# Scores of a job's m moved behind the fifth product of the next job, and ScalarE's read of that product moved ahead of the next high part

## The chip, the cores and the metric

The kernel runs on one NeuronCore of one Trainium2 chip. The metric is the device time of one execution in microseconds (us), median of the runs. A profiled execution gives a span, from the first instruction to the last, and the executions of this kernel lie close together: 2496.1 to 2499.34 us.

## The reference

The input is `x` with 128 graphs of 64 nodes and 768 features, and a 0/1 adjacency matrix of 64 x 64 for each graph. After a layer norm and a ReLU come two layers of graph attention, and the input is added at the end:

```
h = max(layernorm(x), 0)
for l in range(2):
    m_left  = einsum('bsh,oh->bso', h, W_left[l])
    m_right = einsum('bsh,oh->bso', h, W_right[l])
    u_left  = einsum('bih,bjh->bij', h, m_left)  / sqrt(768)
    u_right = einsum('bih,bjh->bij', h, m_right) / sqrt(768)
    u = u_left * triu(adj) + u_right * triu(adj, 1)^T
    e = exp(u) * adj
    attention = e / (sum(e, axis=2) + 1e-10)
    h = relu(layer_norm(attention @ (h @ W_lin[l]^T + b_lin[l])))
return x + h
```

## The kernel before

**Units and jobs.** A unit is eight graphs in one layer, so there are 2 x 16 = 32 units, counted n = 0 to 31; units 0 to 15 are layer 0 and 16 to 31 are layer 1. In each unit the matrices m (left and right) are made in three jobs i = 0, 1, 2 and h_lin (called v) in two jobs j = 0, 1. Every job is one block product done with seven products of half-size blocks, p1 to p7, in place of eight. All operands are split in a high and a low half-precision part, and each block product is three matmuls. A product of an m job is 18 matmuls of 256 columns, one of a v job 9 of 384.

**What a product's bank goes through.** The bank of PSUM called `ps_a` takes p1, p6, p5 and p3 of a job one on top of the other, and between them its running sum is read: after p1 by `t1`, after p6 by `u2`, after p5 by `u4`, all three on ScalarE (ACT in the rows) into the three slots of the tile `stage`, and after p3 directly into the last block. So `p5` may not start before `u2` has read the sum of p1 and p6. VectorE (DVE) adds p2 to slot 0 (`c11`), p4 to slot 1 (`c21`) and p7 to slot 2 (`c22`). Then each of the four blocks of m, named 11, 22, 12 and 21, is split: `m_high` on ScalarE writes the high part, `m_low` on VectorE the low part. `stage` has one copy, so job i + 1 may fill a slot only when `m_low` of job i has read it. The three lines that matter here (ScalarE's `u2` at L671, TensorE's `m_p5` at L1310, TensorE's `scores` at L1357) wait as follows:

```
# u2(n, par, i), i > 0: slot 1 free, p6 there
act.wait_ge(s_m_lo, m_count(3 * n + i - 1, 21))
act.wait_ge(s_p[6], 5 * n + i + 1)
# m_p5(n, par, i)
pe.wait_ge(s_u2, 3 * n + i + 1)
# scores(n, par, i)
pe.wait_ge(s_m_lo, 4 * (3 * n + i) + 4)
# m_high(n, par, i, 11): m_hi has one copy too
wait(act, s_s, job)
```

`M_ORDER` is 11, 22, 12, 21, so the fourth block of a job that VectorE finishes is 21, and `4 * (3 * n + i) + 4` and `m_count(3 * n + i, 21)` are the same count of the same semaphore.

**Scores.** `scores(n, par, i)` multiplies the m of job i (48 small matmuls of 64 columns, high and low parts) into `ps_s`. Those of job 0 and 1 stand among the products of the next job; those of job 2 stand among the v job and are followed by the mask (`masked`, L992), the exponential and, on VectorE behind them, `v_u4` (L952), for which TensorE's `v_p3` waits.

**Order.** Every engine runs a list that is written by hand, one `unit` function each, and all waits are semaphores. SyncE's queue (SP) issues the loads, stores and the transposing transfers that bring pieces of the next unit's h (a `ring` of three slots, filled by `h_hi` on ScalarE and `h_lo` on GpSimd) into TensorE's operand layout. In layer 0 the next unit's rows also pass `x_stats` and `x_shift` (L885 to L896) on VectorE before ScalarE can do their ReLU (`relu`, L640). On VectorE the order at the second pair of rows is `x_stats`, `m_low(n, par, 2, 11)`, `x_shift`, `c22(n, par, 2)`. Units 0, 15 and 16 also prepare weights (`chunk`): ScalarE, GpSimd and VectorE split them between the steps above. TensorE also does the context product (attention times v) of the unit before in four parts.

Of the kernel before, what the change touches and what calls it, by code (L numbers as in the profile page):

```python
# [41 lines left out]
def build(nc, x, adj_rows, adj_pairs, w_chunks, b_lin, ln_a, ln_b, out):  # L42
# [13 lines left out]
    with ExitStack() as ctx:  # L56
# [561 lines left out]
        def _(act):  # L618
# [27 lines left out]
            def h_hi(r, i):  # L646
                first = r < 2
                if first:

                    before = {9: 4, 10: 5, 11: 6, 12: 7, 13: 9, 14: 10, 15: 11}.get(2 * i + r)  # L650
                    if before is not None:
                        act.wait_ge(s_op[before // 2], 32)
                elif i >= RING:
                    act.wait_ge(s_op[i - RING], 16 * (r + 1))
                else:
                    act.wait_ge(s_op[(S1, S4, S3)[i]], 16 * r)
                if i in (A11, A12, A21, A22):
                    act.wait_ge(s_relu, 2 * r + (1 if i in (A11, A12) else 2))
                else:
                    act.wait_ge(s_sum, sum_count(r, i))  # L660
                nc.scalar.activation(piece_ring(r, i)[:, 0, :], piece_at(pair_rows(r), i), ACT.Copy).then_inc(s_hi, 1)  # L661
# [17 lines left out]
            def u4(n, par, i):  # L679
                if i == 0:  # L680
                    wait(act, s_v_lo, v_count(n - 1, 1, 22) if has_before(n) else 0)
                else:
                    act.wait_ge(s_m_lo, m_count(3 * n + i - 1, 22))
                act.wait_ge(s_p[5], 5 * n + i + 1)
                nc.scalar.activation(stage[:, 2, :], ps_a[:, (par + i) % 2, :], ACT.Copy, scale=INV).then_inc(s_u4, 1)

            def m_high(n, par, i, c):
                job = 3 * n + i
                if c == 11:

                    wait(act, s_s, job)
                    act.wait_ge(s_c11, job + 1)
                elif c == 22:
                    act.wait_ge(s_c22, job + 1)
                elif c == 21:
                    act.wait_ge(s_c21, job + 1)
                if c == 12:
                    act.wait_ge(s_p[3], 5 * n + i + 1)
                    nc.scalar.activation(m_at(m_hi, 12), m_part(ps_a[:, (par + i) % 2, :]), ACT.Copy, scale=INV
                                         ).then_inc(s_m_hi, 1)  # L700
                else:
                    nc.scalar.activation(m_at(m_hi, c), m_part(stage[:, slot_of(c), :]), ACT.Copy).then_inc(s_m_hi, 1)  # L702
# [25 lines left out]
            def unit(n, layer, par):  # L728
                before, prep, nl, r = has_before(n), has_next(n), next_layer(n, layer), 2 * (n + 1)

                def chunk(slot):
                    at = chunk_at(n, slot)
                    if at:
                        weight_hi(*at)

                place["pair"] = 0
                t1(n, par, 0)
                if before:
                    v_high(n - 1, 1, 22)
                chunk(0)  # L740
                chunk(1)
                if before:
                    v_high(n - 1, 1, 12)
                m_high(n, par, 0, 11)
                chunk(2)
                chunk(3)
                if before:
                    v_high(n - 1, 1, 21)
                u2(n, par, 0)
                chunk(5)  # L750
                if prep:
                    relu(r, 0, nl)
                    relu(r, 1, nl)
                u4(n, par, 0)
                m_high(n, par, 0, 22)
                chunk(6)
                if prep:
                    h_hi(r, A11)
                t1(n, par, 1)
                chunk(7)  # L760
                chunk(8)
                if prep:
                    h_hi(r, A12)
                m_high(n, par, 0, 12)
                chunk(9)
                if prep:
                    h_hi(r, A21)
                    h_hi(r, A22)
                m_high(n, par, 0, 21)
                chunk(10)  # L770
                chunk(11)
                u2(n, par, 1)
                chunk(12)
                chunk(13)
                if prep:
                    h_hi(r, S2)
                m_high(n, par, 1, 11)
                u4(n, par, 1)
                m_high(n, par, 1, 22)
                chunk(14)  # L780
                if prep:
                    h_hi(r, S3)
                t1(n, par, 2)
                if prep:
                    h_hi(r, S1)
                chunk(15)
                chunk(16)
                m_high(n, par, 1, 12)
                chunk(17)
                if prep:  # L790
                    h_hi(r, S4)
                m_high(n, par, 1, 21)
                chunk(18)
                u2(n, par, 2)
                place["pair"] = 1
                m_high(n, par, 2, 11)
                chunk(19)
                u4(n, par, 2)
                if prep:
                    relu(r + 1, 0, nl)  # L800
                    relu(r + 1, 1, nl)
                m_high(n, par, 2, 22)
                chunk(21)
                if prep:
                    h_hi(r + 1, A11)
                    h_hi(r + 1, A12)
                m_high(n, par, 2, 12)
                chunk(22)
                if prep:
                    h_hi(r + 1, A21)  # L810
                v_high(n, 0, 11)
                if prep:
                    h_hi(r + 1, A22)
                m_high(n, par, 2, 21)
                chunk(25)
                chunk(26)
                softmax(n)
                if prep:
                    h_hi(r + 1, S2)
                v_high(n, 0, 22)  # L820
                chunk(29)
                if prep:
                    h_hi(r + 1, S3)
                v_high(n, 0, 12)
                chunk(30)
                if prep:
                    h_hi(r + 1, S1)
                v_high(n, 1, 11)
                if prep:
                    h_hi(r + 1, S4)  # L830
                v_high(n, 0, 21)
                chunk(33)
                chunk(34)
# [20 lines left out]
            n = UNITS - 1  # L854
# [385 lines left out]
        def _(pe):  # L1240
# [62 lines left out]
            def m_p7(n, par, i):  # L1303
                if i < 2:
                    wait(pe, s_v21, 2 * n - 1 + i)
                else:
                    pe.wait_ge(s_c21, 3 * n + 1)
                m_passes(n, par, i, 7)
# [96 lines left out]
            def unit(n, layer, par):  # L1405
                before, bpar = has_before(n), 1 - par
                m_p1(n, par, 0)
                if before:
                    v_p3(n - 1, bpar, 1)
                m_p2(n, par, 0)  # L1410
                if before:
                    v_p4(n - 1, bpar, 1)
                m_p6(n, par, 0)
                m_p7(n, par, 0)
                next_context(n, 0)
                m_p5(n, par, 0)
                m_p1(n, par, 1)
                next_context(n, 1)
                m_p3(n, par, 0)
                m_p2(n, par, 1)  # L1420
                m_p4(n, par, 0)
                next_context(n, 2)
                m_p6(n, par, 1)
                m_p7(n, par, 1)
                scores(n, par, 0)
                m_p5(n, par, 1)
                m_p1(n, par, 2)
                next_context(n, 3)
                m_p3(n, par, 1)
                m_p2(n, par, 2)  # L1430
                m_p4(n, par, 1)
                m_p6(n, par, 2)
                m_p7(n, par, 2)
                scores(n, par, 1)
                m_p5(n, par, 2)
                v_p1(n, par, 0)
                m_p3(n, par, 2)
                v_p2(n, par, 0)
                m_p4(n, par, 2)
                v_p6(n, par, 0)  # L1440
                v_p7(n, par, 0)
                scores(n, par, 2)
                v_p5(n, par, 0)
                v_p1(n, par, 1)
                v_p3(n, par, 0)
                v_p2(n, par, 1)
                v_p4(n, par, 0)
                sums(n)
                v_p6(n, par, 1)
                v_p7(n, par, 1)  # L1450
                v_p5(n, par, 1)
# [58 lines left out]
```

## Time and profile before

| what | value |
|---|---|
| median of 3 runs | 2498.75 us (2496.1 to 2499.34) |
| profiled execution | 2498.91 us, of it span 2497.2 us |
| mean granted clock of TensorE | 0.975 of full speed |
| busy share: TensorE, VectorE, GpSimd, ScalarE | 92%, 72%, 41%, 37% |
| chain that ended last, by engine | TensorE 54%, VectorE 26%, issue 6%, GpSimd 4%, ScalarE 4%, transfers 3% |

The busy share says which engine has most work, the chain says whose work followed whose. Idle time of an engine is listed with the instruction that ended the wait of the one that follows. In a row, the idle time before an instruction and the line that released it stand in brackets at its end.

### The profile page before, as it was taken

The page shows a single profiled execution, that of the slowest core. Times are in us where ns is not written, and L with a number is a line of the kernel's source. Part 1 is how long each engine was busy: PE and PEld are TensorE (multiplying, and loading weights), DVE is VectorE, ACT ScalarE, POOL GpSimd, SP SyncE. Part 2 cuts the span into 40 slices and gives each one's busy share as a digit, 9 for nine tenths or more (in the row PEclk, how much of TensorE's full clock was granted, in tenths as well). Part 3 has the DMA queues.
Part 4 walks back from the last instruction along what each step waited for, and adds up shares of the span by engine and source line. Part 5 has one row for each costly group of instructions (what it writes and reads, how often), then busy time and mean ns, then how long its engine had stood idle before and what let it go on. Part 6 is the DMA issues. An engine that isn't in the chain of part 4 may idle for free.

```text
span 2497.2 us, 53384 instructions
## 1 busy us (share of the span) xinstructions
PE 2300.2 (92%) x21568; PEld 1806.8 (72%) x21568; DVE 1787.6 (72%) x3290; ACT 934.5 (37%) x1737; POOL 1020.7 (41%) x1060
## 2 busy tenths in 40 slices
PE   2699999999999999999686999999999999999996
PEld 1577777877777787777564877777787777778774
DVE  5577777777777777777675777767777776777776
ACT  3433343334333433434433334343433334343331
POOL 4643444344334434443554334334433433443320
PEclk9799999999999999999888999999999999999998
DMA  7233443443434343344443444445544454444521
GB/s 202 64 74 85 104 103 83 101 103 74 91 98 103 90 99 99 78 94 103 108 108 96 126 123 102 110 114 115 118 125 121 106 106 114 115 117 125 121 77 58
DMA packets 471191, 259.10 MB, mean 104 GB/s; under 512 B 416416, under 2 KB 420512, under 8 KB 470944
## 3 DMA queue, kind: packets, MB, share of 16 engines
q1 hardware_dynamic: 470944, 255.68, 42.3%
q8 instruction: 170, 2.79, 0.5%
q14 instruction: 77, 0.63, 0.1%
HBM read 104.60 MB, written 50.33 MB: 62 GB/s over the span
## 4 chain that ended last, share of the span: by engine, by line
PE 54%; DVE 26%; issue 6%; POOL 4%; ACT 4%; DMA 3%; SPq 1%; DVEq 0%; ACTq 0%; POOLq 0%
PE ps_a L1263 6%; PE ps_a L1261 6%; PE ps_a L1259 6%; PE ps_a L1273 3%; PE ps_a L1277 3%; PE ps_a L1275 3%; DVE m_lo L923 3%; DVE c_bn L1029 3%; PE ps_b L1263 3%; PE ps_b L1261 3%; PE ps_b L1259 3%; DVE z L1062 2%; DVE z L1049 2%; PE ps_b L1277 2%; PE ps_b L1273 2%
## 5 line engine op out<-in xcount | busy, mean ns | idle before, releaser
L497 POOL TENSOR_TENSOR ring<-xr,ring 128x384 f16<-128x384 f32 x496 | 484.8, 990 | 679.8 <-ACT ring L661 679.7
L1259 PE MATMUL ps_a<-hop,w_hi 128*128 128x256 f16 x2304 | 637.9, 277 | 63.1 <-DVE w_lo L864 44.0
L1261 PE MATMUL ps_a<-hop,w_hi 128*128 128x256 f16 x2304 | 637.8, 277 | 0.0
L1263 PE MATMUL ps_a<-hop,w_lo 128*128 128x256 f16 x2304 | 637.5, 277 | 0.0
L923 DVE TENSOR_TENSOR m_lo<-stage,m_hi 128x512 f16<-128x512 f32 x288 | 246.8, 857 | 158.0 <-ACT m_hi L702 158.0
L702 ACT ACTIVATE m_hi<-stage 128x512 f16<-128x512 f32 x288 | 180.7, 628 | 419.6 <-DVE stage L914 260.2
L1259 PE MATMUL ps_b<-hop,w_hi 128*128 128x256 f16 x1152 | 314.1, 273 | 0.0
L1261 PE MATMUL ps_b<-hop,w_hi 128*128 128x256 f16 x1152 | 314.0, 273 | 0.0
L1263 PE MATMUL ps_b<-hop,w_lo 128*128 128x256 f16 x1152 | 314.0, 273 | 0.0
L1259 PEld LDWEIGHTS ps_a<-hop,w_hi 128*128 128x128 f16 x2304 | 228.9, 99 | 109.9 <-issue 35.5
L661 ACT ACTIVATE ring<-xr 128x384 f16<-128x384 f32 x500 | 253.0, 512 | 86.7 <-DMA hop<-ring 86.4
L1273 PE MATMUL ps_a<-wv_hi,hop 128*128 128x384 f16 x768 | 252.3, 328 | 30.8 <-DVE stage L952 23.8
L1261 PEld LDWEIGHTS ps_a<-hop,w_hi 128*128 128x128 f16 x2304 | 228.8, 99 | 39.2 <-issue 0.5
L1277 PE MATMUL ps_a<-wv_hi,hop 128*128 128x384 f16 x768 | 252.2, 328 | 0.0
L1275 PE MATMUL ps_a<-wv_lo,hop 128*128 128x384 f16 x768 | 252.0, 328 | 0.0
L1263 PEld LDWEIGHTS ps_a<-hop,w_lo 128*128 128x128 f16 x2304 | 228.9, 99 | 29.6
L1370 PE MATMUL ps_s<-hop,m_hi 128*128 128x64 f16 x1536 | 148.7, 195 | 78.1 <-DVE m_lo L923 77.9
L525 POOL TENSOR_TENSOR mask<-mask,tri 128x512 f32<-128x512 f32 x32 | 40.7, 1271 | 432.2 <-DMA mask<-adj_rows 432.2
L1370 PEld LDWEIGHTS ps_s<-hop,m_hi 128*128 128x128 f16 x1536 | 137.6, 99 | 93.5 <-DVE m_lo L923 92.2
L1062 DVE SCALAR_TENSOR_TENSOR z<-z,c_scale,b_bc 128x768 f32<-128x768 f32 x128 | 149.4, 1167 | 14.3
L1029 DVE BATCH_NORM_STATS2 c_bn<-ps_c 128x6 f32<-128x384 f32 x252 | 128.5, 551 | 41.3 <-PE ps_c L1389 39.3
L1259 PE MATMUL ps_d<-hop,w_hi 128*128 128x256 f16 x576 | 158.1, 274 | 0.0
(168 smaller groups left out, 5153.7 us busy)
## 6 DMA issues: line engine op xcount, KB each, us to landing
h_rows<-z SPq DMA_DIRECT2D x64, 384.0 KB, 3.1
xr<-h_rows SPq DMA_DIRECT2D x64, 384.0 KB, 3.9
res<-x_rows SPq DMA_DIRECT2D x64, 384.0 KB, 4.4
out<-z SPq DMA_DIRECT2D x64, 384.0 KB, 3.4
xr<-x_rows SPq DMA_DIRECT2D x62, 384.0 KB, 3.9
mask<-adj_rows SPq DMA_DIRECT2D x32, 256.0 KB, 2.7
hop<-ring SPq DMA_TRANSPOSE x505, 2.8
res<-w_chunks SPq DMA_DIRECT2D x14, 384.0 KB, 4.4
```

What stands on the lines that cost most here:

```text
L497: nc.gpsimd.tensor_tensor(to[:, 1, :], piece_at(pair_rows(r), i), to[:, 0, :], ALU.subtract).then_inc(s_lo, 1)
L661: nc.scalar.activation(piece_ring(r, i)[:, 0, :], piece_at(pair_rows(r), i), ACT.Copy).then_inc(s_hi, 1)
L923: nc.vector.tensor_tensor(m_at(m_lo, c), m_part(stage[:, slot_of(c), :]), m_at(m_hi, c), ALU.subtract).then_inc(s_m_lo, 1)
L1029: nc.vector.bn_stats(c_bn[:, i % 2, h, :], banks[:, h, 0:HALF]).then_inc(s_c_bn, 1)
L1062: nc.vector.scalar_tensor_tensor(z[:, i % 2, :], z[:, i % 2, :], c_scale[:, i:i + 1], b_bc[:], ALU.mult, ALU.add).then_inc(s_z2, 1)
L1259: nc.tensor.matmul(to, w_hi[:, w, k, at], h[:, k, :], start=(fresh and oo == 0 and k == 0), stop=False, skip_group_check=True)
L1261: nc.tensor.matmul(to, w_hi[:, w, k, at], h[:, HK + k, :], start=False, stop=False, skip_group_check=True)
L1263: ins = nc.tensor.matmul(to, w_lo[:, w, k, at], h[:, k, :], start=False, stop=(k == HK - 1), skip_group_check=True)
L1273: nc.tensor.matmul(to, h[:, k, at], wv_hi[:, w, k, :], start=(fresh and k == 0), stop=False, skip_group_check=True)
L1275: nc.tensor.matmul(to, h[:, k, at], wv_lo[:, w, k, :], start=False, stop=False, skip_group_check=True)
L1277: ins = nc.tensor.matmul(to, h[:, HK + k, at], wv_hi[:, w, k, :], start=False, stop=(k == HK - 1), skip_group_check=True)
L1370: nc.tensor.matmul(to, hi, h[:, o % HK, at], start=(o == 0 and blk == 0 and q == 0), stop=False, skip_group_check=True)
```

## The change

Two moves in TensorE's list and two in ScalarE's; no instruction is added or removed, and the other three lists are the same.

```diff
@@ scalar
                     h_hi(r, S2)
+                u4(n, par, 1)
                 m_high(n, par, 1, 11)
-                u4(n, par, 1)
                 m_high(n, par, 1, 22)
...
                 u2(n, par, 2)
                 place["pair"] = 1
+                u4(n, par, 2)
                 m_high(n, par, 2, 11)
                 chunk(19)
-                u4(n, par, 2)
                 if prep:
                     relu(r + 1, 0, nl)
@@ tensor
                 m_p7(n, par, 1)
+                m_p5(n, par, 1)
                 scores(n, par, 0)
-                m_p5(n, par, 1)
                 m_p1(n, par, 2)
...
                 m_p7(n, par, 2)
+                m_p5(n, par, 2)
                 scores(n, par, 1)
-                m_p5(n, par, 2)
                 v_p1(n, par, 0)
```

On TensorE, in unit 1 from the end of p7 of job 1 on, the list before reads as follows (`ps_b` is p7's bank, `ps_s` the scores, `ps_a` the bank of p5 and then of p1 of job 2; left out are the rest of the 48 and 18 matmuls):

```order
L1263 MATMUL ps_b<-hop,w_lo 128x256
L1370 MATMUL ps_s<-hop,m_hi 128x64 [waits um_done,m_lo_done]
L1372 MATMUL ps_s<-hop,m_hi 128x64
L1374 MATMUL ps_s<-hop,m_lo 128x64
...
L1259 MATMUL ps_a<-hop,w_hi 128x256 [waits m_u2_read]
...
L1259 MATMUL ps_a<-hop,w_hi 128x256 [waits m_lo_done]
```

At the same place of the changed kernel:

```order
L1263 MATMUL ps_b<-hop,w_lo 128x256
L1259 MATMUL ps_a<-hop,w_hi 128x256 [waits m_u2_read]
...
L1370 MATMUL ps_s<-hop,m_hi 128x64 [waits um_done,m_lo_done]
L1372 MATMUL ps_s<-hop,m_hi 128x64
L1374 MATMUL ps_s<-hop,m_lo 128x64
...
L1259 MATMUL ps_a<-hop,w_hi 128x256 [waits m_lo_done]
```

What stood first after p7 was a wait on `m_lo_done`; now it is a wait on `m_u2_read`, the semaphore of `u2`.

On ScalarE, in unit 1 from `u2` of job 2 on (L677 is `u2`, L702 `m_high` of blocks 11, 22 and 21, L685 `u4`, L640 the ReLU of the next unit's second pair of rows), before:

```order
L677 ACTIVATE stage<-ps_a 128x512 [waits p6_done,m_lo_done]
L702 ACTIVATE m_hi<-stage 128x8x64 [waits m_c11_done,scores_done]
L685 ACTIVATE stage<-ps_a 128x512 [waits p5_done,m_lo_done]
L640 ACTIVATE xr<-xr,x_bias,x_scale 128x768 [waits x_bias_done] x2
L702 ACTIVATE m_hi<-stage 128x8x64 [waits m_c22_done]
```

and in the changed kernel:

```order
L677 ACTIVATE stage<-ps_a 128x512 [waits p6_done,m_lo_done]
L685 ACTIVATE stage<-ps_a 128x512 [waits p5_done,m_lo_done]
L702 ACTIVATE m_hi<-stage 128x8x64 [waits m_c11_done,scores_done]
L640 ACTIVATE xr<-xr,x_bias,x_scale 128x768 [waits x_bias_done] x2
L702 ACTIVATE m_hi<-stage 128x8x64 [waits m_c22_done]
```

The read of p5 and the high part of block 11, which waits for the scores, have changed places, here and in the same way at job 1.

## Rows read from the trace of the kernel before

**Rows 1.** Windows of both steady stretches, per engine: start:end, length, busy (instructions); granted clock, DMA.
```profile
143.60:1225.00 1081.40, 1045.98 (x9911) 825.35 (x9908) 796.39 (x1617) 413.56 (x771) 455.15 (x490) 1.00 0.41 94
1365.00:2440.00 1075.00, 1044.99 (x9954) 829.52 (x9953) 790.20 (x1340) 399.45 (x758) 413.89 (x415) 1.00 0.47 114
```

**Rows 2.** Waits of TensorE, 160 to 1190 us, then 1400 to 2440 us: total, times, longest.
```profile
PE ps_s L1370 <- DVE m_lo L923: 7.6, 15, 0.6
...
PE ps_s L1370 <- DVE m_lo L923: 22.3, 14, 1.6
```

**Rows 3.** Timeline of TensorE, unit 10 of layer 0: first matmul of a pass, start, us.
```profile
833.94 0.20 PE L1370 MATMUL ps_s<-hop,m_hi 128*128 128x64 f16 x1 [0.53 <-DVE m_lo L923]
835.35 0.27 PE L1259 MATMUL ps_a<-hop,w_hi 128*128 128x256 f16 x1
837.32 0.27 PE L1259 MATMUL ps_a<-hop,w_hi 128*128 128x256 f16 x1
...
850.08 0.19 PE L1370 MATMUL ps_s<-hop,m_hi 128*128 128x64 f16 x1
...
863.49 0.20 PE L1370 MATMUL ps_s<-hop,m_hi 128*128 128x64 f16 x1
```

**Rows 4.** Timeline of TensorE, a unit of layer 1: first matmuls of scores 0 and 1.
```profile
1987.31 0.20 PE L1370 MATMUL ps_s<-hop,m_hi 128*128 128x64 f16 x1 [1.59 <-DVE m_lo L923]
...
2003.45 0.19 PE L1370 MATMUL ps_s<-hop,m_hi 128*128 128x64 f16 x1
```

**Rows 5.** Timeline of ScalarE, same unit of layer 1.
```profile
1987.29 0.60 ACT L677 ACTIVATE stage<-ps_a 128x512 f32<-128x512 f32 x1 [1.60 <-DVE m_lo L923]
...
2002.29 0.60 ACT L677 ACTIVATE stage<-ps_a 128x512 f32<-128x512 f32 x1 [0.76 <-DVE m_lo L923]
```

**Rows 6.** Timeline of VectorE, same unit of layer 1.
```profile
1986.12 1.14 DVE L923 TENSOR_TENSOR m_lo<-stage,m_hi 128x512 f16<-128x512 f32 x1
...
1991.09 0.68 DVE L923 TENSOR_TENSOR m_lo<-stage,m_hi 128x512 f16<-128x512 f32 x1
```

**Rows 7.** Timeline of ScalarE, the unit of Rows 3.
```profile
851.68 0.63 ACT L702 ACTIVATE m_hi<-stage 128x512 f16<-128x512 f32 x1 [2.62 <-PE ps_s L1374]
...
854.49 1.03 ACT L640 ACTIVATE xr<-xr,x_bias,x_scale 128x768 f32<-128x768 f32 x1 [0.18 <-DVE x_bias L896]
...
861.37 0.52 ACT L661 ACTIVATE ring<-xr 128x384 f16<-128x384 f32 x1 [1.30 <-DMA hop<-ring]
861.80 0.61 ACT L702 ACTIVATE m_hi<-stage 128x512 f16<-128x512 f32 x1
```

**Rows 8.** Timeline of VectorE, the unit of Rows 3.
```profile
853.70 0.68 DVE L923 TENSOR_TENSOR m_lo<-stage,m_hi 128x512 f16<-128x512 f32 x1
854.30 0.15 DVE L896 SCALAR_TENSOR_TENSOR x_bias<-x_mv,x_scale 128x1 f32<-128x1 f32 x1
...
862.45 0.98 DVE L923 TENSOR_TENSOR m_lo<-stage,m_hi 128x512 f16<-128x512 f32 x1 [0.79 <-ACT m_hi L702]
```

**Rows 9.** Timeline of TensorE: three waits of two to two and a half microseconds.
```profile
1350.56 0.34 PE L1273 MATMUL ps_a<-wv_hi,hop 128*128 128x384 f16 x1 [2.42 <-DVE wv_lo L864]
...
2471.72 0.32 PE L1387 MATMUL ps_c<-v_hi,att_hi 128*128 128x384 f16 x1 [1.96 <-DVE att_lo L1022]
...
2477.66 0.50 PE L1387 MATMUL ps_c<-v_hi,att_hi 128*128 128x384 f16 x1 [2.32 <-DVE z L1049]
```

**Rows 10.** Windows behind those waits: length, TensorE busy; granted clock, DMA share, GB/s.
```profile
1350.56:1355.67 5.11, 5.11 (x27) 0.67 0.21 43
2471.72:2475.34 3.62, 3.26 (x18) 1.00 0.00 0
2477.66:2479.76 2.10, 2.10 (x6) 0.50 0.00 0
```

**Rows 11.** Timeline of all engines, unit 16: scores 1, and `u2` of job 2.
```profile
1342.01 0.24 PE L1370 MATMUL ps_s<-hop,m_hi 128*128 128x64 f16 x1 [14.04 <-DVE m_lo L923]
...
1342.28 0.57 ACT L677 ACTIVATE stage<-ps_a 128x512 f32<-128x512 f32 x1
```

## The prediction

> **What bounds the kernel now.** I read the windows of the two steady stretches first, then TensorE's waits, then the three engines' timelines in one unit of each layer. In the windows TensorE is busy for 1045.98 of 1081.40 us in layer 0 and for 1044.99 of 1075.00 us in layer 1, both at granted clock 1.00 [rows 1]. So TensorE is the bound: what it stalls is lost, and all its idle time in both stretches is 35.4 + 30.0 = 65 us. The wait that the change aims at, that of the scores' first matmul for `m_low`, is 7.6 us in units 1 to 14, in 15 waits, and 22.3 us in units 17 to 31, in 14 waits, the last unit having none [rows 2]. At scores 0 it is 0.53 us in unit 10 [rows 3] and 1.59 us in unit 25 [rows 4], and the longest of each stretch, 0.6 and 1.6 us, show that the units are alike [rows 2]; scores 1 have no idle time ahead of them in either layer [rows 3, 4]. Longer waits stand only in the units that load weights, of which the row shows one of 14.04 us [rows 11].
>
> **What the move replaces.** In layer 1 the `m_low` of block 21 ends at 1986.12 + 1.14 = 1987.26 [rows 6]. Two instructions are released by that same event: the scores on TensorE at 1987.31 [rows 4] and `u2` of the next job on ScalarE at 1987.29, after 1.60 us of idleness that this `m_low` ended [rows 5]. The code gives the reason: `u2` writes slot 1 of `stage`, which that `m_low` reads. p5 needs `u2`. So with p5 in front, TensorE waits for the same event and then for the whole of `u2`, 0.60 us [rows 5]. With the 0.05 us that lay between the end of `m_low` and the first matmul, p5 starts at 1987.29 + 0.60 + 0.05 = 1987.94, and the wait grows by 1987.94 - 1987.31 = 0.63 us, from 1.59 to 2.22. In layer 0 it grows from 0.53 to 1.16. The p5 pass then no longer runs behind the scores, but that saves nothing: the same 1.97 us of p5 (837.32 - 835.35) and 1.41 us of scores (835.35 - 833.94) are done in the other order [rows 3].
>
> Terms: 14 x 0.63 = 8.8 us in layer 1 and 14 x 0.63 = 8.8 us in layer 0. The price cannot be more than 0.63 each, since scores 0 then follow p5 with their operand long there, and it would be below nothing only if `u2` were done before p7 ends, which is a rival below.
>
> **What stands behind the scores at job 1.** `m_high` of block 11 now starts about 1.60 us (851.68 - 850.08 in layer 0 [rows 3, 7]) after the start of a scores pass that begins 1.97 us later than p5. In layer 1 that is 1987.94 + 1.97 + 1.60 = 1991.5, ending at 1992.15 with its 0.63 us [rows 7], where `m_low` of block 11 ran at 1991.09 [rows 6]. VectorE's chain is so about 1.1 us later, TensorE only 0.63. It ends at `u2` of job 2: 2002.29 + 0.60 = 2002.89 [rows 5] becomes at most 2003.99, and p5 of job 2 can start at 2003.45 + 0.63 = 2004.08 [rows 4]. I cost it at nothing; the cover is 0.1 us, and if it is gone the price is at most some 0.5 us in 14 units, 7 us.
>
> **The second place, layer 0.** p5 of job 2 starts at 850.08 + 0.63 = 850.71, the scores 1.97 later at 852.68 [rows 3], and `m_high` 1.60 us behind that (851.68 - 850.08 now), at 854.28 to 854.91 [rows 7]. `m_low` of block 11, at 853.70 now without a wait, cannot start before 854.95: 1.25 us later, of which 0.63 is the shift of everything [rows 8]. Queued behind it on VectorE is `x_shift`, at 854.30 now [rows 8], for which the ReLU waits (854.49) [rows 7]. The ReLU feeds the ring of pieces, whose fourth must wait 1.30 us for a transfer that frees its slot, and right behind that piece on ScalarE is `m_high` of block 21, job 2 (861.80) [rows 7]. Its `m_low` ends at 862.45 + 0.98 = 863.43 [rows 8], and scores 2 start at 863.49 [rows 3], 0.06 us later: there is no slack. So scores 2 are 1.25 us later and not 0.63, and behind them mask, exponential and `v_p3` follow at fixed distance. Term: 14 x 0.62 = 8.7 us; bounds 0, if a shorter transfer or `m_low` takes it up, and 8.7. In layer 1 the ReLU does not wait for `x_shift`, so nothing is added there. ScalarE's `u4` moving ahead of `m_high` costs nothing by itself: both are the same instructions, and `u4` waits for a p5 that is earlier than the scores.
>
> **Units 0, 15 and 16.** In unit 16, `u2` of job 2 stands behind a weight split and ends at 1342.28 + 0.57 = 1342.85, where the scores start at 1342.01 [rows 11]: with 0.05 us that is 0.89 us more. The next weight split on ScalarE waits behind the `m_high` that waits for the scores, so up to a pass of 1.97 us [rows 3] comes on top. Bounds 0.89 and 2.86; I take 1.7 for each of the three units, 5 us in all.
>
> **The clock.** The new wait in layer 1 is 2.22 us. The trace has three waits around it: behind 1.96 us the granted clock stayed 1.00, behind 2.32 us it was 0.50 (the 1.2 GHz level of the two), and behind 2.42 us 0.67 over the next 5.11 us [rows 9, 10]. A wait of 2.22 is nearest to the 2.32 one. If the clock falls, the price is by the 5.11 us window 5.11 x (1 - 0.67) = 1.69 us each time [rows 10]. Bounds: 0 and 14 x 1.69 = 23.7 us; I take 23.7, by the nearest row. The 1.16 us of layer 0 is below the 1.59 us that leaves the clock at 1.00 throughout layer 1 [rows 1, 4], so nothing falls there. The Trainium skill (TensorE: Matmul & The Clock Gate, section Why this matters for your kernels) warns of idle gaps between bursts of matmuls only from a length above all three of these waits; by that rule the clock would hold and the sum would be 2530 us. The trace does not agree with it at 2.32 and 2.42 us [rows 9, 10].
>
> **Sum.** 8.8 + 8.8 + 8.7 + 5 = 31.3 us without the clock, and 55.0 us with it. On the profiled execution's 2498.91 us (its span of 2497.2 and 1.7 around it) that is 2530 and 2554 us; the median of the runs is 0.16 us lower, which changes nothing. A measurement of this kernel can tell about 0.2%, 5 us, from no change.
>
> **Rivals.**
> *The clock holds.* The new wait falls on the other side, as 1.96 us did. For it: 2.22 lies between a wait that kept the clock and one that lost it, 0.10 us from the edge. Then 2530 us, or 2522 without the layer 0 term. Chance 0.32.
> *Faster: p5 fills the wait.* If `u2` of job 1 were done when p7 ends, at 1987.31 - 1.59 = 1985.72, the wait would vanish: 22.3 + 7.6 = 30 us [rows 2], and up to 1.97 us at the long wait in each of the three weight units, so 2498.9 - 36 = 2463 us. It decides at whether `u2` ends before 1985.72; the row has it start at 1987.29, ended by the same `m_low` [rows 5]. Chance 0.05.
> *No change.* A later wait of TensorE takes the 0.63 us up. The one that could is `v_p3`'s for `v_u4`; but this follows scores 2 at a fixed distance on VectorE, so it moves along. 2499 us, chance 0.04.
> *Worse.* The clock falls in layer 0 too, where scores 2 get a wait of their own: 14 x 1.69 = 23.7 us more, 2578 us. Chance 0.07.
>
> **How the numbers follow.** The forecast case, new wait and fallen clock in layer 1, has 0.52: 2554 us, and 2545 to 2563 by the bounds of its terms. The range 2519 to 2566 takes in the case in which the clock holds, with and without the layer 0 term, and leaves out the faster, the unchanged and the worst case, 0.16, and a little at the edges. Faster 0.05, within 0.2% 0.04, slower 0.91.
>
> **What would show it.** In the changed kernel the wait of the scores' line for `m_low` should be nearly gone from TensorE's waits at scores 0, and a wait of p5's line for L677 of 1.1 to 1.2 us in layer 0 and about 2.2 us in layer 1 should stand in its place. Scores 2 in layer 0 should show about 0.7 us of waiting for `m_low`. The windows of layer 1 should show a granted clock of about 0.95 in place of 1.00; if it is 1.00, the clock step is wrong. If p5 starts right behind p7, the first step is wrong and with it all the others. If the ReLU of the second pair moves by no more than scores 0 do, the layer 0 term is wrong.

## The result and the profile after

The changed kernel takes 2546.57 us in the median of 6 runs (2534.22 to 2552.41), the kernel before 2496.16 us (2494.47 to 2499.34): a ratio of 1.0194, with an interval of 1.0167 to 1.0222. It is slower, by 50 us. The forecast was 2554 us. The profiled execution took 2542.89 us, of it a span of 2541.2 us, at a mean granted clock of 0.973, and its trace is read below. The six runs lie 18 us apart where those of before lie 5 apart; a cause for that spread is told with the clock. One of the five runs of the experiment e9, further down, took 3600.23 us at a mean granted clock of 0.63, and the ratio given for e9 leaves this slow run out.

The windows of the two steady stretches of the changed kernel, with the columns of [rows 1]:

```profile
143.60:1225.00 1081.40, 1040.08 (x9853) 819.62 (x9852) 786.66 (x1606) 409.93 (x762) 445.30 (x484) 1.00 0.40 92
1400.00:2480.00 1080.00, 1040.10 (x9803) 824.80 (x9802) 775.49 (x1321) 393.34 (x745) 409.83 (x411) 0.99 0.45 111
```

TensorE's waits in the changed kernel, first from 160 to 1210 us, then from 1420 to 2480 us (total, times, longest), beside [rows 2]:

```profile
PE ps_a L1259 <- ACT stage L677: 16.0, 14, 1.2
PE ps_s L1370 <- DVE m_lo L923: 11.5, 14, 1.8
...
PE ps_a L1259 <- ACT stage L677: 31.1, 14, 2.2
...
PE ps_s L1370 <- DVE m_lo L923: 1.0, 1, 1.0
```

The wait that stood at scores 0 is gone there and has come back, longer, at p5: 16.0 us in 14 waits in place of 7.6 in 15, and 31.1 us in place of 22.3. In layer 0 the scores' line is still in the list, with 11.5 us; that is now scores 2, which had waited in two of the 14 units before, for 0.2 us each (these two are among the 15 waits). The timeline of TensorE in unit 10 of the changed kernel shows both places, with the first matmuls of p5, of scores 0 and of scores 2:

```profile
845.85 0.28 PE L1259 MATMUL ps_a<-hop,w_hi 128*128 128x256 f16 x1 [1.17 <-ACT stage L677]
...
847.83 0.19 PE L1370 MATMUL ps_s<-hop,m_hi 128*128 128x64 f16 x1
...
876.00 0.20 PE L1370 MATMUL ps_s<-hop,m_hi 128*128 128x64 f16 x1 [0.70 <-DVE m_lo L923]
```

p5 waits 1.17 us where scores 0 had waited 0.53 [rows 3], scores 0 follow without a wait, and scores 2 wait 0.70 us. In layer 1 all 14 steady units show the same wait of p5. Here are two of them on TensorE, and then `u2` on ScalarE ahead of the first:

```profile
2023.39 0.40 PE L1259 MATMUL ps_a<-hop,w_hi 128*128 128x256 f16 x1 [2.22 <-ACT stage L677]
...
2098.76 0.28 PE L1259 MATMUL ps_a<-hop,w_hi 128*128 128x256 f16 x1 [2.22 <-ACT stage L677]
```

```profile
2022.74 0.60 ACT L677 ACTIVATE stage<-ps_a 128x512 f32<-128x512 f32 x1 [1.61 <-DVE m_lo L923]
```

As before [rows 5], `u2` waits for the `m_low` of the old job; p5 starts 0.05 us after it has ended (2022.74 + 0.60 = 2023.34). The two waits are equal, but what follows is not. The windows of these two p5 passes, each from its first matmul to the first one of the scores (length, TensorE busy, other engines; then the granted clock):

```profile
2023.39:2027.02 3.63, 3.63 (x18) 2.61 (x19) 2.97 (x5) 0.36 (x1) 0.91 (x1) 0.53 0.62 191
2098.76:2100.73 1.97, 1.97 (x18) 1.77 (x19) 1.82 (x4) 0.36 (x1) 0.91 (x1) 1.00 0.91 364
```

The same 18 matmuls take 3.63 us at a clock of 0.53 and 1.97 us at 1.00. At a granted clock of 0.50 TensorE is at the lower of its two levels, 1.2 GHz, so it spent most of the first pass there. In this trace the clock fell behind 8 of the 14 waits and held behind the other 6.

Where the 44 us between the two profiled executions lie can be read from the starts of scores 2 in units 0, 14, 16 and 31, first in the changed kernel and then in the kernel before:

```profile
137.57 0.20 PE L1370 MATMUL ps_s<-hop,m_hi 128*128 128x64 f16 x1 [0.45 <-DVE m_lo L923]
...
1171.84 0.20 PE L1370 MATMUL ps_s<-hop,m_hi 128*128 128x64 f16 x1 [0.93 <-DVE m_lo L923]
...
1383.86 0.20 PE L1370 MATMUL ps_s<-hop,m_hi 128*128 128x64 f16 x1 [0.56 <-DVE m_lo L923]
...
2496.16 0.19 PE L1370 MATMUL ps_s<-hop,m_hi 128*128 128x64 f16 x1
```

```profile
139.77 0.20 PE L1370 MATMUL ps_s<-hop,m_hi 128*128 128x64 f16 x1 [0.50 <-DVE m_lo L923]
...
1153.48 0.20 PE L1370 MATMUL ps_s<-hop,m_hi 128*128 128x64 f16 x1
...
1362.75 0.20 PE L1370 MATMUL ps_s<-hop,m_hi 128*128 128x64 f16 x1 [0.56 <-DVE m_lo L923]
...
2452.16 0.19 PE L1370 MATMUL ps_s<-hop,m_hi 128*128 128x64 f16 x1
```

| stretch | before | after | difference |
|---|---|---|---|
| up to scores 2 of unit 0 | 139.77 | 137.57 | -2.2 |
| units 1 to 14 | 1013.71 | 1034.27 | +20.6 |
| units 15 and 16 | 209.27 | 212.02 | +2.8 |
| units 17 to 31 | 1089.41 | 1112.30 | +22.9 |

### The profile page after: what moved, and what is told of

It is laid out like the page before. It is cut to its first block, busy times and chain, and to the rows that moved or that the text cites. A ratio compares the mean times of both kernels' runs of the same rounds, so it can differ in the third digit from the quotient of the medians.

```text
span 2541.2 us, 53384 instructions
## 1 busy us (share of the span) xinstructions
PE 2309.3 (91%) x21568; PEld 1812.0 (71%) x21568; DVE 1779.7 (70%) x3290; ACT 935.9 (37%) x1737; POOL 1015.4 (40%) x1060
## 4 chain that ended last, share of the span: by engine, by line
PE 51%; DVE 26%; issue 7%; ACT 6%; POOL 4%; DMA 4%; SPq 1%; DVEq 0%; ACTq 0%; POOLq 0%
PE ps_a L1259 6%; PE ps_a L1263 6%; PE ps_a L1261 6%; DVE m_lo L923 3%; PE ps_a L1273 3%; DVE c_bn L1029 3%; PE ps_a L1277 3%; PE ps_a L1275 3%; DMA hop<-ring 3%; PE ps_b L1263 2%; PE ps_b L1259 2%; PE ps_b L1261 2%; DVE z L1062 2%; DVE z L1049 2%; PE ps_s L1370 2%
## 5 line engine op out<-in xcount | busy, mean ns | idle before, releaser
L702 ACT ACTIVATE m_hi<-stage 128x512 f16<-128x512 f32 x288 | 180.6, 627 | 391.2 <-DVE stage L914 260.0
L1259 PE MATMUL ps_d<-hop,w_hi 128*128 128x256 f16 x576 | 158.7, 276 | 0.0
L1261 PE MATMUL ps_d<-hop,w_hi 128*128 128x256 f16 x576 | 158.6, 275 | 0.0
L1263 PE MATMUL ps_d<-hop,w_lo 128*128 128x256 f16 x576 | 158.4, 275 | 0.0
```

The costliest lines, as they stand in the source:

```text
L1259: nc.tensor.matmul(to, w_hi[:, w, k, at], h[:, k, :], start=(fresh and oo == 0 and k == 0), stop=False, skip_group_check=True)
L1261: nc.tensor.matmul(to, w_hi[:, w, k, at], h[:, HK + k, :], start=False, stop=False, skip_group_check=True)
L1263: ins = nc.tensor.matmul(to, w_lo[:, w, k, at], h[:, k, :], start=False, stop=(k == HK - 1), skip_group_check=True)
```

## The experiments

Twelve kernels were run, each 4 to 11 times in rounds beside the kernel before (2496.45 to 2498.76 us in its medians there).

### Each job's moves alone (e1, e2)

e1 has of the change only what concerns job 1 (p5 of job 1 ahead of scores 0, `u4` of job 1 ahead of the high part of block 11), e2 only what concerns job 2. On TensorE, e1 against the kernel before:

```diff
                 m_p7(n, par, 1)
+                m_p5(n, par, 1)
                 scores(n, par, 0)
-                m_p5(n, par, 1)
```

Expected of e1: 

> Only the moves at job 1 (p5 of job 1 ahead of scores 0, u4 of job 1 ahead of the high part); job 2 stays as before. Theory A, the shared slot: p5 must wait for u2, which the same m_low releases as the scores, so TensorE's wait there grows by 0.63 us in 28 units, 17.6 us, and the clock falls in some units of layer 1, 8 of them in the profiled run of the changed kernel, 1.69 us each: 2496 + 17.6 + 13.5 = 2527 us (2514 if the clock never falls). Scores 2 in layer 0 lose their new wait of 0.7 us. Theory B, ScalarE's order: the loss is the later high parts at both jobs; then job 1 alone, whose chain has slack in layer 0, costs little: 2496 to 2505 us.

Expected of e2: 

> Only the moves at job 2 (p5 of job 2 ahead of scores 1, u4 of job 2 ahead of the high part); job 1 stays as before. Theory A: u2 of job 2 is done before p7 of job 2 ends in the steady units of both layers, so p5 waits for nothing there; the cost is the layer 0 term, m_low of block 11 and x_shift behind it 0.62 us later, which scores 2 show as a wait of about 0.7 us: 14 x 0.62 = 8.7 us, and about 5 us in the three units that prepare weights: 2496 + 13.7 = 2510 us, clock as before. Theory B: half of the 50 us and more: 2520 us or above.

Measured: e1 2536.04 us, ratio 1.0152 (1.0131 to 1.0173); e2 2510.71 us, ratio 1.0061 (1.0048 to 1.0075). TensorE's waits of e1 from 160 to 1190 us:

```profile
PE ps_a L1259 <- ACT stage L677: 16.1, 14, 1.5
...
PE ps_s L1370 <- DVE m_lo L923: 4.1, 5, 1.8
```

and of e2 in the same stretch, then from 1425 to 2400 us:

```profile
PE ps_s L1370 <- DVE m_lo L923: 16.3, 26, 0.8
...
PE ps_s L1370 <- DVE m_lo L923: 20.6, 13, 1.6
```

The two halves of the cost sit apart much as the prediction had them: the wait of p5 for `u2` comes with job 1, the 0.7 us at scores 2 in every unit of layer 0 with job 2 (26 waits, those of scores 0 at about 0.5 us and those of scores 2). In layer 1 job 2's moves cost nothing: 1.6 us at scores 0 as before, and the clock held. e2 met its number; e1 came out 9 us above. In its profile the clock fell in 11 of 14 units and not in 8, which is some 5 us, and most of the rest stands in layer 0: scores 2 wait there in five units, 0.3 to 1.8 us each and 4.1 us in all, where I had expected them to lose their wait. In the unit with the longest of them VectorE's `x_stats` started late, because the load of the next unit's rows landed late, and with it `x_shift`, the ReLU and what follows:

```profile
565.58 1.02 DVE L885 BATCH_NORM_STATS2 x_bn<-xr 128x6 f32<-128x384 f32 x2 [4.24 <-DMA xr<-x_rows]
```

The p5 passes of seven successive units of layer 1 in e1, each from its first matmul to the first of the scores (the granted clock is the third number from the end):

```profile
1490.15:1493.33 3.18, 3.18 (x18) 2.33 (x19) 2.92 (x5) 0.36 (x1) 0.91 (x1) 0.61 0.53 176
1565.12:1568.18 3.06, 3.06 (x18) 2.31 (x19) 2.80 (x5) 0.36 (x1) 0.92 (x1) 0.64 0.47 158
...
1864.97:1867.53 2.56, 2.56 (x18) 2.06 (x19) 2.30 (x5) 0.36 (x1) 0.91 (x1) 0.76 0.41 160
1939.91:1941.88 1.97, 1.97 (x18) 1.76 (x19) 1.82 (x4) 0.35 (x1) 0.91 (x1) 1.00 0.56 223
```

Ahead of each stands a wait of 2.22 to 2.23 us. From unit to unit less of the slow stretch falls into the pass, which gets shorter by 0.11 to 0.15 us each time, and in the seventh unit it is missing. A unit with a fall is 1565.12 - 1490.15 = 74.97 us long in this trace; the one without, to the next p5 at 2013.25, is 2013.25 - 1939.91 = 73.34, so a fall costs about 1.6 us in these six units, wherever it begins.

### The clock fed during the wait (e3, e11, e12)

The changed kernel with matmuls into a free bank ahead of p5 of job 1, in the 14 steady units of layer 1; 10 of them in e3, 2 in e11, 5 in e12. p5 starts when it did, and only the idle time ahead of it is shorter.

```diff
+            def feed(n, par):
+                if not (has_next(n) and n > NGROUP):
+                    return
+                h = hop[par][OPERAND[7]]
+                pe.wait_ge(s_c11, 3 * n + 2)
+                for k in range(10):
+                    nc.tensor.matmul(ps_d[:, 0:2 * P], w_hi[:, 0, 0, 0:P], h[:, 0, :], start=True, stop=True,
+                                     skip_group_check=True)
...
                 m_p7(n, par, 1)
+                feed(n, par)
                 m_p5(n, par, 1)
```

Expected of e3: 

> The changed kernel with ten matmuls of 256 columns more in units 17 to 30, into a bank that is free at that time and whose result nobody reads, ahead of p5 of job 1: about 1.1 us of work inside the 2.22 us wait for u2. p5 starts at the same moment. If the falling clock is a part of the loss, the granted clock in layer 1 is 1.00 again, p5 of job 1 takes 2.13 us in each unit, and the time is 2496 + 31 = 2527 us with runs that lie close together (the changed kernel's spread over 18 us). If the clock is no part of it: as the changed kernel, 2547 us, or more by the added work.

Expected of e11: 

> The changed kernel with 2 extra matmuls of 256 columns, whose result nobody reads, ahead of p5 of job 1 in the 14 steady units of layer 1 (10 of them in the kernel that feeds the clock). p5 starts when it did, so TensorE's wait there is cut by about 0.2 us, to 2.0 us. Theory (the clock falls at waits near 2.2 us in some units and not in others, and a wait of the length of 1.96 us, behind which it stayed, is on the safe side): no falls, 2529 us as with 10 extra matmuls. Rival 1 (the edge is not sharp): it falls in about half as many units as in the changed kernel, 5 of 14, 2537 us. Rival 2 (the length of the wait matters little between 1.6 and 2.2 us): 8 to 11 falls, 2545 us.

Expected of e12: 

> The same with 5 extra matmuls: the wait that is left is about 1.7 us, near the 1.59 us that left the clock alone in the kernel before. Theory: no falls, 2529 us. Rival 1 (edge not sharp): none or 1 or 2 falls, up to 2533 us. Rival 2: 8 to 11 falls, 2545 us.

Measured: e3 2529.09 us, ratio 1.013 (1.0116 to 1.0144); e11 2551.34 us, ratio 1.021 (1.0194 to 1.0226); e12 2530.44 us, ratio 1.0139 (1.0123 to 1.0156). The wait of p5 in layer 1, from 1425 to 2400 us, in e3, in e11 and in e12:

```profile
PE ps_a L1259 <- ACT stage L677: 15.8, 14, 1.1
```

```profile
PE ps_a L1259 <- ACT stage L677: 26.1, 13, 2.0
```

```profile
PE ps_a L1259 <- ACT stage L677: 23.5, 14, 1.7
```

In e3 and e12 no p5 pass of the 14 units was longer than 1.98 us, and in e11 11 of 14 were. So TensorE, kept running with work that is of no use, gives back 16 to 17 us, and the clock term is a cost of its own beside the wait. My theory for e11 was wrong: waits of 2.0 us lose the clock about as often as those of 2.22, which is the time that the second rival had. Three of the 14 waits of 2.0 us kept the clock, so the single wait of 1.96 us that had kept it in the kernel before [rows 9, 10] bounded nothing. That 1.7 us is safe is not shown either: one of the four runs of e12, without a trace, took 2538.34 us at a mean clock of 0.976, the other three 2528.94 to 2530.56 us at 0.978 to 0.980.

### The second pair's shift put first (e4)

The changed kernel with `x_shift` ahead of the low part of block 11, job 2, on VectorE:

```diff
                     x_stats(r + 1, 0)
                     x_stats(r + 1, 1)
-                m_low(n, par, 2, 11)
-                chunk(19)
                 if stats:
                     x_shift(r + 1, 0)
                     x_shift(r + 1, 1)
+                m_low(n, par, 2, 11)
+                chunk(19)
```

Expected: 

> The changed kernel with one more move on VectorE: x_shift of the next unit's second pair ahead of m_low of block 11, job 2, so that the ReLU of layer 0 does not wait behind the late high part. If the layer 0 term is what the prediction says, the waits of scores 2 in units 1 to 14 (11.5 us in all in the changed kernel) go nearly to nothing and the time falls by 14 x 0.62 = 8.7 us, from 2547 to 2538 us, the clock falls of layer 1 aside. If scores 2 are late for another reason (the ring's transfers, the later m_low itself): no change within 2 us and the waits stay.

Measured: 2534.71 us, ratio 1.0153 (1.0134 to 1.0172). TensorE's waits from 160 to 1190 us:

```profile
PE ps_a L1259 <- ACT stage L677: 15.9, 14, 1.2
...
PE ps_s L1370 <- DVE m_lo L923: 1.1, 2, 1.0
```

The wait at scores 2 falls from 11.5 to 1.1 us and the wait of p5 stays. That is the layer 0 term: the low part does not delay scores 2 by what it feeds on TensorE, but by the `x_shift`, ReLU and ring piece queued behind it. Units 1 to 14, from scores 2 to scores 2, are 12 us shorter than in the changed kernel, 3 more than expected; in layer 1 the clock fell in 10 units.

### One engine's moves alone (e8, e9)

e8 has only ScalarE's two moves, e9 only TensorE's.

Expected of e8: 

> ScalarE's two moves alone; TensorE's list is that of the kernel before. Theory: the cost sits in TensorE's order, not in the read of p5 that moves. ScalarE's moves alone cost nothing in layer 1 and at job 1. In layer 0 the high part of block 11, job 2, has to stand behind the read of p5, which ends about 1.2 us later than that high part now starts, so the low part, `x_shift`, the ReLU, the ring and the scores of job 2 are that much later: 14 x 1.2 = 17 us, and about 5 us in the weight units: 2518 us, with a wait of the scores for the low part of about 1.2 us in layer 0 at scores 2, and none of p5's line for L677. Rival (the read of p5 ahead of the high part is what costs): the whole 48 us of the change, 2545 us.

Expected of e9: 

> TensorE's two moves alone; ScalarE's list is that of the kernel before. Theory: p5 ahead of the scores makes the wait of 1.2 and 2.2 us and the falls of the clock by itself, so this is the changed kernel's time, 2545 us, with the same waits of p5's line for L677. Rival (ScalarE's order matters): with the high part of block 11 in front, it waits for the scores with the read of p5 behind it, so the same sums come later; more than 2555 us.

Measured: e8 2523.06 us, ratio 1.0109 (1.0096 to 1.0123); e9 2551.39 us, ratio 1.0215 (1.0201 to 1.0229). TensorE's waits of e8 from 160 to 1190 us, with v_p3's for `v_u4` from 1425 to 2400 us behind it:

```profile
PE ps_s L1370 <- DVE m_lo L923: 25.4, 27, 2.0
...
PE ps_a L1273 <- DVE stage L952: 8.8, 13, 0.7
```

and of e9 from 1425 to 2400 us:

```profile
PE ps_a L1259 <- ACT stage L677: 28.9, 13, 2.2
```

TensorE's order alone makes the whole cost, with the same wait of p5 and 11 falls of the clock. ScalarE's order alone costs 27 us and not 21: the scores of layer 0 wait 18 us more than before, about as expected, but layer 1, which I had put at nothing, is some 5 us longer, about half of it at v_p3, which waits up to 0.7 us there where it waited 0.5 (7.0 us in 14 waits before). One of the waits at scores 2 in layer 0, in unit 9, is longer than the others, and the clock fell behind it. Here are the wait and a window behind it, with a granted clock of 0.57:

```profile
802.02 0.20 PE L1370 MATMUL ps_s<-hop,m_hi 128*128 128x64 f16 x1 [2.03 <-DVE m_lo L923]
```

```profile
803.00:807.00 4.00, 4.00 (x33) 2.19 (x30) 2.66 (x4) 1.23 (x4) 2.74 (x3) 0.57 0.18 34
```

The two engines' moves do not add up (27 + 55 against 50): ScalarE's are a cost without TensorE's. With them they are a small help at most: a unit of layer 1 without a fall is 1653.27 - 1579.71 = 73.56 us long in e9, from p5 to p5, and 2172.10 - 2098.76 = 73.34 us in the changed kernel, which makes 3 us in 14 units; the rest of the 5 us between the two lies within the spread of the runs.

### The wait taken away (e5, e6, e7, e10)

These keep block 21 of job 1, in the 29 units that load no weights, in a place of its own: the first part of the h_lin tile, which is idle from the context product to the v job. `u2` of job 1 then has no low part of the old job to wait for, only the context product of the unit before. `u2` of job 2, which still writes slot 1, finds it freed a job earlier and waits for the low part of job 0; the sums and parts of block 21 (left out below) go to the same place.

```diff
+        def apart(n, i):
+            return i == 1 and n not in (0, NGROUP - 1, NGROUP)
+
+        def m_stage(n, i, c):
+            if c == 21 and apart(n, i):
+                return v_hi[:].rearrange("p a h -> p (a h)").bitcast(F32)[:, 0:512]
+            return stage[:, slot_of(c), :]
...
+                elif apart(n, i):
+                    act.wait_ge(s_av, 4 * (n - 1) + 3)
+                elif apart(n, i - 1):
+                    act.wait_ge(s_m_lo, m_count(3 * n, 21))
...
-                nc.scalar.activation(stage[:, 1, :], ps_a[:, (par + i) % 2, :], ACT.Copy, scale=INV).then_inc(s_u2, 1)
+                nc.scalar.activation(m_stage(n, i, 21), ps_a[:, (par + i) % 2, :], ACT.Copy, scale=INV).then_inc(s_u2, 1)
```

e5 is this with job 1's moves of the change. e6 is e5 with `u2` of job 1 also ahead of the high part of block 21, job 0, on ScalarE. e7 has the place and the early `u2`, but none of the change's moves. e10 is the whole change with both.

Expected of e5: 

> Job 1's moves alone (p5 ahead of the scores of job 0 on TensorE, the read of p5 ahead of the high part of block 11 on ScalarE), and in the 29 units that load no weights the sum of block 21 of job 1 is kept in the first part of the h_lin tile, which is idle then, instead of in slot 1 of the staging tile. So `u2` of job 1 writes where no low part of block 21, job 0, has to have read, and p5 has nothing of the old job to wait for. Theory (p5 is late because `u2` may not write slot 1 until that low part has read it): p5 starts close behind p7, the wait of p5's line for L677 falls to at most about 0.5 us in layer 1 and to about nothing in layer 0, the scores of job 0 no longer wait, the clock does not fall in the steady units of layer 1, and about 0.7 us in each of 14 units of layer 0 and 1.06 us in each of 14 units of layer 1 are gained on the kernel before: 25 us, with some 2 us lost in the weight units, 2473 us. Rival (p5 ahead of the scores is dear by itself, as the scores fill the time in which `u2` reads): the time stays at the 2536 us of job 1's moves alone.

Expected of e6: 

> The kernel with the own slot for block 21 of job 1, and `u2` of job 1 moved ahead of the high part of block 21, job 0, on ScalarE, in the same 29 units. Theory: whatever wait of p5 is left in layer 1 (about 0.5 us, as `u2` stands behind that high part) goes too; the next wait is that of the scores for the low part, about 0.6 us later than p5 ends. 2470 us, 3 us below the kernel with the own slot alone. Rival: `u2` in front delays the high part of block 21 and with it the low part by the 0.6 us that `u2` takes, so the scores wait by as much as p5 gains: the same time as the kernel with the own slot alone.

Expected of e7: 

> The own slot for block 21 of job 1 and the earlier `u2` of job 1, as in the fastest kernel so far, but with none of the change's moves: p5 stands behind the scores, as in the kernel before. Theory (slot and order are worth something only together): the scores of job 0 still wait 0.5 us in layer 0 and 1.6 us in layer 1 for the low part of block 21, and `u2` being early helps nobody: the time before, 2496 us, within 0.2%. Rival (the slot alone was the gain, whatever the order): 2463 us.

Expected of e10: 

> The whole change, with the own slot for block 21 of job 1 and the earlier `u2` of job 1 in the 29 units that load no weights. Theory: p5 of job 1 no longer waits and the clock no longer falls in the steady units of layer 1; the layer 0 term at scores 2 (0.7 us in 14 units) and the weight units' share of job 2 remain, together the 14 us that job 2's moves cost alone: 2463 + 14 = 2477 us, faster than the kernel before by 20 us. Rival (job 2's moves meet the same wait, as their `u2` reads and writes a slot that is freed late): p5 of job 2 waits and the clock falls there; 2500 us or more.

| kernel | us | ratio to before | interval |
|---|---|---|---|
| e5, place, job 1's moves | 2473.32 | 0.9904 | 0.9891 to 0.9918 |
| e6, and early `u2` | 2462.82 | 0.9863 | 0.985 to 0.9877 |
| e7, place and early `u2`, no move | 2501.41 | 1.0009 | 1.0 to 1.0018 |
| e10, place, early `u2`, whole change | 2476.27 | 0.9914 | 0.9901 to 0.9928 |

In e5 what is left of p5's wait in layer 1 (the line for `u2`'s read is L689 there) is this, from 1425 to 2400 us:

```profile
PE ps_a L1271 <- ACT v_hi L689: 6.6, 13, 0.5
```

and ScalarE's timeline in one unit shows why: `u2` stands behind the high part of block 21.

```profile
1965.90 0.63 ACT L714 ACTIVATE m_hi<-stage 128x512 f16<-128x512 f32 x1 [5.98 <-DVE stage L926]
1966.44 0.58 ACT L689 ACTIVATE v_hi<-ps_a 128x512 f32<-128x512 f32 x1
```

In e6, TensorE's timeline in the same unit of layer 1 has the last matmul of p7, p5 and scores 0 without any wait:

```profile
1956.64 0.27 PE L1278 MATMUL ps_b<-hop,w_lo 128*128 128x256 f16 x1
1956.75 0.27 PE L1274 MATMUL ps_a<-hop,w_hi 128*128 128x256 f16 x1
...
1958.72 0.19 PE L1385 MATMUL ps_s<-hop,m_hi 128*128 128x64 f16 x1
```

and VectorE's has the low part of block 21, job 0:

```profile
1957.32 1.15 DVE L938 TENSOR_TENSOR m_lo<-stage,m_hi 128x512 f16<-128x512 f32 x1
```

It ends at 1958.47, 0.25 us before the scores start: p5 now covers the time in which the low part is made. I had expected scores 0 to wait 0.6 us here, and put the gain over e5 at 3 us; it is 10. In e7 the scores' line waits as in the kernel before, from 160 to 1190 us and from 1425 to 2400 us:

```profile
PE ps_s L1385 <- DVE m_lo L938: 8.9, 17, 0.7
...
PE ps_s L1385 <- DVE m_lo L938: 20.8, 13, 1.6
```

So the place with the early `u2` is worth nothing by itself, and job 1's order by itself costs 39 us (e1); together they gain 34. The whole change costs 50 us without them and gains 22 with them. In e10 no wait of p5 of job 1 is left in the steady units, and from 160 to 1190 us the wait at scores 2 is still there, the price of job 2's moves:

```profile
PE ps_s L1385 <- DVE m_lo L938: 10.3, 14, 1.3
```

e6, with job 2 left as it was, is the fastest version found.

## Why the prediction was right, and where it was not

**The wait moves to p5 and grows by 0.63 us: as predicted.** 0.53 became 1.17 us in layer 0 and 1.59 became 2.22 in layer 1, in all the steady units but one (unit 5, with 0.69 us in place of 0.07), by the event that the prediction named. e5 shows that it is the slot: with another place to write to, the wait falls to 0.5 us in layer 1 and to nothing in layer 0.

**The stand behind it at job 1, costed at nothing: as predicted.** p5 of job 2 has no wait in layer 1 in any run here with job 1's moves. The working behind it was too careful: of VectorE's 1.1 us nothing reaches `u2` of job 2, which in unit 26 of the changed kernel ends at 2113.74 + 0.60 = 2114.34, 0.56 us before p5 starts, and not 0.1:

```profile
2113.74 0.60 ACT L677 ACTIVATE stage<-ps_a 128x512 f32<-128x512 f32 x1 [0.76 <-DVE m_lo L923]
```

```profile
2114.90 0.27 PE L1259 MATMUL ps_a<-hop,w_hi 128*128 128x256 f16 x1
```

**The layer 0 term: mechanism right, size too small.** The chain of unit 10 in the changed kernel, VectorE's low part of block 11 and `x_shift`, then ScalarE's ReLU, ring piece and high part of block 21:

```profile
866.22 0.69 DVE L923 TENSOR_TENSOR m_lo<-stage,m_hi 128x512 f16<-128x512 f32 x1 [0.19 <-ACT m_hi L702]
866.83 0.22 DVE L896 SCALAR_TENSOR_TENSOR x_bias<-x_mv,x_scale 128x1 f32<-128x1 f32 x2
```

```profile
867.01 1.94 ACT L640 ACTIVATE xr<-xr,x_bias,x_scale 128x768 f32<-128x768 f32 x2 [0.83 <-DVE x_bias L896]
...
873.88 0.52 ACT L661 ACTIVATE ring<-xr 128x384 f16<-128x384 f32 x1 [1.29 <-DMA hop<-ring]
874.31 0.61 ACT L702 ACTIVATE m_hi<-stage 128x512 f16<-128x512 f32 x1
```

Scores 1 and p5 of job 2 follow each other in both kernels, in the other order, and the first of the two starts at 861.99 here and at 850.08 in [rows 3]. Counted from there, the low part is at 4.23 us in place of 3.62 and the high part of block 21 at 12.32 in place of 11.72 [rows 7, 8]: 0.61 and 0.60 us later, and the wait of the ring piece for its transfer is the same 1.29 against 1.30. Nothing took it up. The sum over layer 0 is 11.5 us and not 8.7, as each unit waits about 0.70 and not 0.62 us and three wait longer, up to 1.8 us in unit 3. There `x_stats` had waited 4.25 us for the load of the next rows, which the prediction did not have. e4 gives nearly all of it back.

**Units 0, 15 and 16: too much.** 5 us were put in; together they differ by -2.2 + 2.8 = 0.6 us. The long waits did grow, by 0.6 to 0.9 us (unit 16's from 14.04 to 14.68, less than the lower bound of 0.89), but some of it came back behind them: in unit 0 the first pass of the v job took 3.06 us before and takes 1.64 us now, at the higher clock.

**The clock: the step that was mis-sized.** The prediction said that the clock falls behind each of the 14 waits of 2.22 us in layer 1, by the nearest row, for 23.7 us. It fell behind 8 of them in the profiled execution, 8 x 1.6 = 13 us, and behind 11, 10 and 11 in e1, e4 and e9, where p5 waits as long. The price of one was near the 1.69 us forecast: 3.63 - 1.97 = 1.66 us in the pass, and about 1.9 with what follows by the profiles of e11 and e12 (2551.34 - 2530.31 = 21.0 us for 11 falls). The window of layer 1 has a clock of 0.99. The 0.95 that the prediction gave as a sign did not follow from its own price: 23.7 of 1075 us make 0.98. Taking the clock's part off the profiled time gives 2542.9 - 13 = 2530 us, the sum without the clock, though that is luck in part, as two errors of 3 to 4 us cancel, in layer 0 and in the weight units. The number of falls would also explain the spread of the runs: 2530 with 0 to 14 falls of 1.6 to 1.9 us is 2530 to 2557 us, and the six runs lie between 2534 and 2552, the slower the lower their mean clock (0.977 at 2534.22, 0.968 at 2552.41). Falls were counted only in runs with a trace; that the other runs differ by their number is inferred. The runs come out between the sum with all falls, 2554 us, and the sum with none, and the range had room for both. The Trainium skill (TensorE: Matmul & The Clock Gate, section Why this matters for your kernels) warns of idle gaps only from a length above these waits, and by that rule the clock would have held, at 2530 us. The runs do not agree, with falls behind 2.22 us and, in e11, behind 2.0 us.

**The rivals.** That p5 fills the wait was priced at 2463 us, on the condition that `u2` ends before p7 does. e6 makes that condition true for job 1 and takes 2462.82 us, but without job 2's moves; the whole change under that condition is e10, at 2476.27 us, as the layer 0 term stays, which the rival had left out. The clock holding (2530 us) is what e3 and e12 show when fed, at 2529.09 and 2530.44 us. Nothing took up the wait as the rival of no change had it, and in layer 0 the clock stayed at 1.00, against the worst case.

## What to carry to other kernels

Before moving work in front of a wait, look up what releases the work that is moved: where the same event releases both, the move only puts one more stage between the event and the bound engine. Where that event is a slot being freed, a place of its own for the value and the new order are one change; here the order alone was a loss and the place alone no gain. A wait of the bound engine should also be priced for what it does to the clock, and as a number of falls between none and all when it lies near waits that went either way.

## What the runs showed of the hardware

Waits of TensorE of one and the same length lost the clock in some units and not in others: behind 2.22 us in 8, 11, 10 and 11 of 14 units in four kernels, behind 2.0 us in 11 of 14 and once behind 2.03 us (e8), and in the traces behind the waits of 1.7 us (e12), 1.6 us (before, e2, e7, e8) and 1.1 us (e3) in none. In e1 the slow stretch drifts through six successive units before it misses one, so something besides the length of the wait decides; what that is stays open here. An idle TensorE also loses a little more than the idle time listed: a unit of layer 1 went from 72.72 us to 70.95 in e6, 1.77 us less for a wait of 1.59, which fits that the matmuls of two passes that follow without a wait overlap by about 0.16 us, as the profile gives their ends (p7's last matmul in the rows of e6 ends at 1956.64 + 0.27 = 1956.91, and p5 has started at 1956.75).
